# A statically scheduled graph network kernel: new durations, landing times and priorities in the table that orders its steps

### What does this kernel compute?

```python
h = relu(layernorm(x)); x = x + gat(h, adj, W, a_src, a_dst)             # one head, slope 0.2, masked softmax
h = relu(layernorm(x)); x = x + multihead_gat_ffn(h, adj, W_heads, ...)  # 4 heads, elu, output head, elu, FFN, layernorm
h = relu(layernorm(x)); x = x + deg * (h @ Wi.T + b) + adj @ (h @ Wj.T)  # message passing
h = relu(layernorm(x)); x = x + masked_attention(h, adj, Wq, Wk, Wv, Wo) # 8 heads of 32
```

### What was edited?

Every number in the tables that `interleave` reads is replaced, and one entry is new (`gb` has a landing time). Some durations get a second, longer number. Handlers, waits, tiles, banks and the dependence graph are untouched; what each engine does is the same set of instructions in another order.

```diff
-STEPS = {"stats": ("D", 982), "coef": ("G", 1277), ... "lo": ("D", 602), "proj": ("P", 1300), ...
+STEPS = {"stats": ("D", 990, 1075), "coef": ("G", 1300), ... "lo": ("D", 602, 689), "proj": ("P", 1482, 1648), ...
...
-"msg": ("P", 2589) ... "nbr": ("P", 870) ... "q": ("P", 1306), "k": ("P", 1306), "v": ("P", 1306)
+"msg": ("P", 2900, 3043) ... "nbr": ("P", 1025, 1196) ... "q": ("P", 1540, 1685), "k": ("P", 1440, 1645), "v": ("P", 1600, 1688)
...
-HOP = {"PA": 220, "PD": 289, "PG": 224, "AD": 152, "AP": 262, "AG": 170, "DP": 256, "DA": 135, "DG": 155,
-       "GA": 75, "GD": 167}
+HOP = {"PA": 38, "PD": 39, "PG": 60, "AD": 32, "AP": 52, "AG": 60, "DP": 55, "DA": 34, "DG": 60,
+       "GA": 60, "GD": 60}
...
-SET_TIMES = {"adjf": 335, "dots0": 1597, ... "lo1": 1225, "dots1": 1880, "bias": 728, "dots5": 1440, ...
+SET_TIMES = {"adjf": 335, "dots0": 1640, ... "lo1": 1280, "dots1": 2300, "bias": 728, "dots5": 1620, ...
...
-ARRIVE = {"adjf": 4050, "split0": 4780, "dots0": 5510, "bob": 8180, "split1": 16300, "dots1": 19220, "split5": 22860,
-          "dots5": 22860, "bias": 26130}
-ARRIVE_TURN = (4050, 8180, 9020, 9750, 10480, 11930, 11930, 12660)
-ARRIVE_X = (3320, 6230, 6960, 13390)
+ARRIVE = {"adjf": 3900, "split0": 11800, "dots0": 11800, "bob": 15000, "split1": 26900, "dots1": 29300, "split5": 34300,
+          "dots5": 34300, "bias": 40200, "gb": 40200}
+ARRIVE_TURN = (3900, 15000, 15700, 16400, 17500, 19900, 19900, 21300)
+ARRIVE_X = (3150, 12600, 14600, 24000)
...
-FAVOUR = (0, 558512, -116344, -1212)
-URGENT = {"relu": 2010963, "norm": 1852180, "score": 1756731, "x0": 1587505, "pturn": 1271927, ... "gb": -1541588}
-SET_FAVOUR = {"mask": 1558445, "lo5": 537456, ... "split1": -922774, "wlo": -1070377}
+FAVOUR = (424546, 11576943, -1295999, 851239)
+URGENT = {"eturn": 74349300, "leak": 48099651, "q": 38533416, "ks": 38378184, "eT": 37965368, ... "wo": -67111742}
+SET_FAVOUR = {"lo0": 33236618, "whi": 21975311, ... "adjf": -27106941, "cols5": -41400236}
```

More of the change, by code:

```diff
@@ L47 @@
 TURN = {LN0: 0, LN1: 1, LN2: 2, LN3: 3}
-STEPS = {"stats": ("D", 982), "coef": ("G", 1277), "norm": ("A", 986), "turn": ("P", 434), "hi": ("A", 478),
[12 rows of a table removed]
-LONG_STEPS = {("rinv", GATS): (666,), ("proj", 5): (5220,), ("vals", 0): (528,), ("vals", 5): (528,), ("rinv", 0): (314,),
-              ("expo", H1): (716,), ("elu", H1): (1548,), ("coef", LN2): (2651, 1277), ("coef", LN3): (2651, 1277)}
-HOP = {"PA": 220, "PD": 289, "PG": 224, "AD": 152, "AP": 262, "AG": 170, "DP": 256, "DA": 135, "DG": 155,
-       "GA": 75, "GD": 167}
+STEPS = {"stats": ("D", 990, 1075), "coef": ("G", 1300), "norm": ("A", 1000, 1093), "turn": ("P", 434, 600),
[15 rows of a table added]
+LONG_STEPS = {("rinv", GATS): (866, 751), ("proj", 5): (5900, 6053), ("vals", 0): (545, 658), ("vals", 5): (545, 658),
+              ("rinv", 0): (314, 540), ("expo", H1): (716, 833), ("elu", H1): (1560, 1647), ("coef", LN2): (2700, 1300),
+              ("coef", LN3): (2700, 1300)}
+HOP = {"PA": 38, "PD": 39, "PG": 60, "AD": 32, "AP": 52, "AG": 60, "DP": 55, "DA": 34, "DG": 60,
+       "GA": 60, "GD": 60}
 SETUP = -1
@@ L81 @@
 }
-SET_TIMES = {"adjf": 335, "dots0": 1597, "lo0": 675, "mask": 1631, "wlo": 602, "lo1": 1225, "dots1": 1880, "bias": 728,
-             "dots5": 1440, "cols5": 324, "bob": 335, "split0": 520, "whi": 478, "split1": 520, "split5": 520, "wturn": 434,
+SET_TIMES = {"adjf": 335, "dots0": 1640, "lo0": 675, "mask": 1720, "wlo": 650, "lo1": 1280, "dots1": 2300, "bias": 728,
+             "dots5": 1620, "cols5": 324, "bob": 335, "split0": 520, "whi": 478, "split1": 520, "split5": 520, "wturn": 434,
              "bvo": 861, "lo5": 1225}
-STEPS.update({name: (e, SET_TIMES[name]) for e in SET_STEPS for name, _ in SET_STEPS[e]})
@@ L87 @@
-ARRIVE = {"adjf": 4050, "split0": 4780, "dots0": 5510, "bob": 8180, "split1": 16300, "dots1": 19220, "split5": 22860,
-          "dots5": 22860, "bias": 26130}
-ARRIVE_TURN = (4050, 8180, 9020, 9750, 10480, 11930, 11930, 12660)
-ARRIVE_X = (3320, 6230, 6960, 13390)
-ISSUE = {"P": 2, "A": 0, "D": 0, "G": 0}
-FAVOUR = (0, 558512, -116344, -1212)
[L96 to L110, removed]
+STEPS.update({name: (e, SET_TIMES[name], SET_TIMES[name] + 110) for e in SET_STEPS for name, _ in SET_STEPS[e]})
+ARRIVE = {"adjf": 3900, "split0": 11800, "dots0": 11800, "bob": 15000, "split1": 26900, "dots1": 29300, "split5": 34300,
+          "dots5": 34300, "bias": 40200, "gb": 40200}
@@ new lines @@
+ARRIVE_TURN = (3900, 15000, 15700, 16400, 17500, 19900, 19900, 21300)
+ARRIVE_X = (3150, 12600, 14600, 24000)
+ISSUE = {"P": 2, "A": 0, "D": 0, "G": 0}
+FAVOUR = (424546, 11576943, -1295999, 851239)
+URGENT = {"eturn": 74349300, "leak": 48099651, "q": 38533416, "ks": 38378184, "eT": 37965368,
+          "score": 32338770, "ehi": 32261758, "lo": 30844347, "pturn": 30398815, "elo": 29404522,
+          "sd": 27408531, "elu": 24075046, "qs": 23955100, "onorm": 23865672, "spturn": 23846798,
+          "elast": 22538132, "down": 22224056, "ysum": 22130147, "x0": 21904024, "hi": 18696163,
+          "self": 16141097, "pvals": 15618837, "vs": 12354378, "up": 10077350, "pnorm": 9184552,
+          "mhi": 8694197, "k": 8203468, "turn": 7780700, "expo": 6547887, "norm": 6373337,
+          "spvals": 5366032, "edge": 2884446, "mix": 1796958, "x2": 1751959, "stats": -208693,
+          "klo": -1229492, "vals": -1811719, "mlo": -3297617, "rinv": -3659790, "x1": -3663286,
+          "logit": -4803656, "dst": -5191505, "sprob": -7036398, "prob": -9038536, "smax": -11305817,
+          "done": -11632066, "sdp": -13514679, "v": -19664959, "nbr": -19943757, "relu": -19981991,
+          "oturn": -22224297, "proj": -28724825, "coef": -32187257, "msg": -33552518,
+          "gain": -36914543, "gb": -38039394, "smix": -39857448, "qlo": -43116945, "oT": -51253110,
+          "wo": -67111742}
@@ L113, in times @@
+SET_FAVOUR = {"lo0": 33236618, "whi": 21975311, "bvo": 17434257, "dots5": 6888313, "split5": 6162512,
+              "split1": 2237028, "lo5": 1089135, "lo1": -504460, "bob": -2194482, "mask": -5262751,
+              "dots0": -5863500, "wlo": -6089132, "split0": -7178029, "dots1": -12617286,
+              "wturn": -13852328, "bias": -25020258, "adjf": -27106941, "cols5": -41400236}
 def times(step):
```

### Where does the old version spend its time?

One profiled execution on the slowest core, in us unless ns is written; L12 is line 12 of the kernel. 1 busy time (PEld: TensorE's weight loads), 2 busy tenths in 40 slices (PEclk: granted clock), 3 DMA queues, 4 the chain that ended last, 5 costly groups with the idle time before them and its releaser, 6 DMA issues.

```text
span 281.8 us, 5321 instructions; the slowest of 8 cores (276.1 to 281.8 us)
## 1 busy us (share of the span) xinstructions
PE 246.4 (87%) x1729; PEld 212.4 (75%) x1729; DVE 200.8 (71%) x684; ACT 185.4 (66%) x484; POOL 86.7 (31%) x160
## 2 busy tenths in 40 slices
PE   1095888699999778999999997999989999999985
PEld 1084776488888567999889976998777998888763
DVE  1285699989999999998774587869677665445342
ACT  1264896454988878778734564466767767889850
POOL 3041149502024241222674456575333300000000
PEclk9999899889999999999999999999999999999999
DMA  5899830000000000000000000000000000010012
GB/s 134 184 247 337 177 79 0 1 3 0 0 0 3 0 0 3 1 0 2 0 0 2 1 0 2 1 0 2 1 3 0 2 0 2 2 40 2 0 40 74
DMA packets 8247, 9.52 MB, mean 34 GB/s; under 512 B 536, under 2 KB 7708, under 8 KB 8092
## 3 DMA queue, kind: packets, MB, share of 16 engines
q1 hardware_dynamic: 8220, 9.18, 12.2%
HBM read 8.13 MB, written 1.05 MB: 33 GB/s over the span
## 4 chain that ended last, share of the span: by engine, by line
PE 47%; DVE 19%; issue 8%; ACT 8%; DMA 4%; DVEq 4%; SPq 4%; POOL 4%; POOLq 1%; ACTq 0%
PE bankA L1145 8%; PE bankB L1332 7%; PE bankB L1145 7%; PE bankB L1230 6%; PE bankA L1350 4%; DMA X<-in_x 4%; DVE LG L944 4%; SPq L545 3%; DVE LG L935 3%; PE bankB L1370 3%; PE bankB L1243 2%; DVE EL L814 2%; PE bankA L1265 2%; ACT PR L727 2%; DVE PR L981 2%
## 5 line engine op out<-in xcount | busy, mean ns | idle before, releaser
L748 ACT ACTIVATE PT<-bankB 128x512 f32<-128x512 f32 x48 | 26.9, 596 | 12.8 <-PE bankB L1230 12.7
L646 POOL TENSOR_TENSOR QK<-EL,ER 128x256 fp32r<-128x256 f32 x24 | 19.6, 839 | 43.5 <-ACT ER L769 43.5
L1230 PE MATMUL bankB<-ident,PR 128*128 128x128 f32 x192 | 27.5, 278 | 3.9 <-ACT PR L727 1.9
L727 ACT ACTIVATE PR<-LG,NMX 128x256 f32<-128x256 f32 x48 | 23.9, 504 | 6.4 <-DVE NMX L944 6.4
L1230 PEld LDWEIGHTS bankB<-ident,PR 128*128 128x128 f32 x192 | 21.1, 141 | 7.8 <-ACT PR L727 2.4
L944 DVE CUSTOM_DVE_ANT_0 LG<-LG,LK 128x256 f32<-128x256 f32 x48 | 23.5, 532 | 1.0 <-ACT LK L719 0.8
L1332 PE MATMUL bankB<-QK 32*128 32x256 f32 x192 | 24.1, 293 | 0.1
L1332 PEld LDWEIGHTS bankB<-QK 32*128 32x128 f32 x192 | 20.1, 184 | 4.2 <-issue 3.5
L696 ACT ACTIVATE HN<-X,NMR,RS 128x256 f32<-128x256 f32 x32 | 17.5, 594 | 8.3 <-POOL NMR L615 8.1
L610 POOL TENSOR_TENSOR NM<-zero,MV 128x2 f32<-128x2 f32 x20 | 4.6, 231 | 56.4 <-DVE MV L904 56.4
L1083 DVE CUSTOM_DVE_ANT_0 LK<-bankB,mask 128x256 f32<-128x256 f32 x32 | 12.0, 422 | 10.7 <-PE bankB L1332 10.4
(11 more groups left out here) (225 smaller groups left out, 763.2 us busy)
## 6 DMA issues: line engine op xcount, KB each, us to landing
X<-in_x SPq DMA_DIRECT2D x4, 256.0 KB, 10.4
ET<-in_L_gnn_W_heads SPq DMA_DIRECT2D x4, 256.0 KB, 8.4
ET<-in_L_gnn_a_heads SPq DMA_DIRECT2D x1, 1024.0 KB, 12.9
ET<-in_L_gnn_W_out SPq DMA_DIRECT2D x1, 1024.0 KB, 13.4
out_dram<-ET SPq DMA_DIRECT2D x4, 256.0 KB, 2.2
VAL<-in_L_gnn_W SPq DMA_DIRECT2D x1, 512.0 KB, 9.6
LK<-in_adj SPq DMA_DIRECT2D x1, 256.0 KB, 2.9
VAL<-in_L_gnn_W SPq DMA_DIRECT2D x1, 256.0 KB, 4.2
```

What stands on the lines that cost most here:

```text
L646: ins = pool.tensor_tensor(EQ[s][:, c * H1 + e, :], EL[s][:, c, :], ER[s][:, e * K + c, :].bitcast(f32), ALU.subtract)
L727: ins = act.activation(PR[s][:, t, :], LG[s][:, t, :], ACT.Exp, bias=NMX[s][:, t:t + 1], scale=-1.0, accum_out=SUM[g % 2][s][:, t:t + 1])
L748: act.activation(PT[s][:, :, :], two(bank), ACT.Copy).then_inc(pvals_up[s], 1)
L1230: last = pe.transpose(bank[:, j * N + t * P:j * N + (t + 1) * P], PR[s][:, t, j * P:(j + 1) * P], ident[:, :])
```

### What were the times without the change?

| | before |
|---|---|
| median of 3 runs (lowest to highest) | 284.08 us (282.45 to 285.9) |
| span of the profiled execution, slowest core | 281.8 us |
| spans of the 8 cores | 276.1 to 281.8 us |
| TensorE (PE) busy | 246.4 us, 87% |
| VectorE (DVE) busy | 200.8 us, 71% |
| ScalarE (ACT) busy | 185.4 us, 66% |
| GpSimd (POOL) busy | 86.7 us, 31% |

### What was expected?

TensorE was taken to bound the kernel, busy 246.4 of 281.8 us, so an order could only win back idle time: 284.1 - 4 (early) - 2 (84 to 112 us) = 278.1 us, range 272 to 284.5 us.

### Faster or slower?

New time over old: 1.0179, so slower.

| | before | after |
|---|---|---|
| median | 284.33 us (282.45 to 285.9, 4 runs) | 289.19 us (288.38 to 290.32, 4 runs) |
| ratio, 95% interval | | 1.0179 (1.0115 to 1.0243) |
| span of the profiled execution, slowest core | 281.8 us | 288.5 us |
| spans of its 8 cores | 276.1 to 281.8 us | 283.6 to 288.5 us |
| median over the cores of 7 and of 4 runs | 278.8 us | 284.6 us |

(The 278.8 us come from the profiled execution and six later runs of before.)

What follows compares the result with a forecast made beforehand.

Steps and rivals of the forecast that it cites:

- from 112 us to the end: Rest of the span, nearly full of TensorE work: the new order gains nothing there and TensorE's busy time stays unchanged.
- The early part: TensorE's idle 4.0 + 2.4 + 3.7 = 10.1 us after the first stretch: about 4 us expected back.
- The waits named as signs: TensorE waiting 3.7 us for HL and 2.4 us for VAL, taken to show an early order planned for late data.
- one landing time, that of the last X: Last X lands at 24.2 us; old table 13.4, new 24.0: suggests the early order was planned for data 4 to 14 us late.
- The middle: 84 to 112 us: about 2 of TensorE's 4.6 idle us expected back, VectorE being busy 26.7 of 28 us.
- The way to the other side, 288 us: Priorities outweigh remaining chain length; slots bunch or one is left over: 4 us new idle time, early part unchanged, 288 us.

### Why was the prediction wrong?

Forecast were 278.1 us, with a range of 272 to 284.5 us. Measured were 289.19 us where before has 284.33 us.

**The step that failed: from 112 us to the end the new order gives nothing, "nor does its busy time change".** TensorE's busy time did change, and this is the main cause of the outcome. The prediction took the time that a step holds TensorE as a property of the step. It is a property of the pair. A score step (queries by keys, K = 32) costs 0.58 us when the next step is a score step in other rows of the array, 0.82 us when it is one in the same rows, and 0.90 us before most other steps; a smix step (probabilities by values) costs 0.24 us before a smix step in other columns, 0.46 us before one in the same columns, and 0.56 us before other work. The old order had 12 and 9 of the cheap pairs, the new one 5 and 3. With the spturn steps, which transpose the probabilities between the two, score and smix hold TensorE for 57.9 us after and for 52.2 us before: 5.7 us, beside 5.8 us lost in the median over the cores (below: the median core).

Four changes of one thing each bear this out. With TensorE's steps pulled apart by at most 4 places in the kernel before, the median core lost 13.8 us. With some of them brought together in the kernel after, it got back 3.2 us of the 5.8 us (one run). With every engine's order kept as it is in the kernel after, and only the head pairs rotated between slots, so that more of the neighbours read other rows and write other columns, the three kinds of step went from 57.9 to 54.8 us, and the ratio to the kernel before was 1.0012 (0.9979 to 1.0045) where it had been 1.0179 in an earlier series (the kernel after was not run again beside the rotated one); the median core stayed 2.4 us behind that of before. Rotated the other way, the kernel before lost 2.4 us in its median core. The tables, old and new, hold one duration for a score step wherever it stands (646, then 700 ns), so the simulation that orders the steps cannot see this cost.

The Trainium skill, in "TensorE: Matmul & The Clock Gate", Part 3 (packing small matmuls), has matmuls at different tile positions run at the same time in the one array, and its summary table says of small-K matmuls "K=32 single mm = same time as K=128; gain is tile concurrency". The traces here agree with both: one score matmul of 32 rows lasts 291 to 293 ns in either order and a product of 128 rows and as many columns 280 to 312 ns, and eight smix matmuls of 278 ns each cost 0.24 us in all before a smix step in other columns. That it is this concurrency which acts between steps of different slots is the reading that fits. The rotated kernels show that the cost hangs on the rows and columns, not what goes on inside the array.

**The early part: about 4 us were to come back of the 10.1 us of TensorE's idle time between 14 and 56 us.** Mis-sized. The 10.1 us were those of the slowest core; the mean of the 8 cores was 8.4 us, and after it is 8.3 us, so 0.1 us of the 4 us came back. (Another 0.6 us came from the first 14 us, of which the prediction expected nothing.) The waits named as signs did shrink (that for HL from 3.7 to 1.1 us), and others opened: on the slowest core 9.7 us for the small loads of `brow` and `bob` (bias vectors), and later a layer norm that waited on GpSimd behind setup products. The new table has these loads land at 15.0 us. The turn that waits for them began between 11.8 and 18.7 us on the 8 cores, at 18.4 us on core 1 and at 18.7 us on core 3, and these are the two slowest cores of the profiled execution (288.5 and 287.0 us, the others 283.6 to 284.9 us). The prediction had checked one landing time, that of the last X (24.2 us, where the new table says 24.0 us), and taken it as a sign for all. It also put the data at 4 to 14 us later than the old table has them; from one table to the other all but the very first, which hardly moved, move by 6.3 to 14.1 us.

**The middle: about 2 us were to come back of the 4.6 us of idle time between 84 and 112 us.** That happened: idle time there went from 4.6 to 2.4 us in the mean of the cores. It was lost again from 56 to 84 us (0.1 to 1.6 us) and from 140 to 168 us (1.6 to 2.8 us), on which the forecast had counted as full. All in all the new order saves 1.8 us of idle time (29.5 to 27.7 us up to the last matmul) and pays 7.9 us of busy time (245.86 to 253.75 us), net 6.1 us, all as means of the 8 cores.

**The way to the other side, 288 us, came near in its time and not in its cause.** It counted on slots that bunch together in one phase and on 4 us of new idle time in the middle or at the end. From 196 us on idle time fell, from 1.8 to 0.1 us. And bunching would have been good for TensorE: the old order ran three slots in step through attention, and it was pulling such steps apart that cost 13.8 us. That 288 us lay close to the measured time was luck.

What stays open: of the 7.9 us of TensorE's time about 2 us lie outside the three attention kinds, 1.2 us of them in the mixing steps of the graph layers; no run took them apart. How much the late small loads add on the slowest core was not tested by a run either; the median core, which they hold up less, lost 5.8 us all the same. Why pulling the steps apart cost nearly twice the forecast (13.8 us in the median core for 7.3 us) is explained for 2.0 us only.

### What carries over to other kernels?

Before an order is changed on an engine that is full, ask whether its steps cost the same beside any neighbour: compare the busy time of one group of lines, at an unchanged mean of one instruction, and the instructions started in a full stretch. Where small-K or small-M matmuls of independent work items meet, see that they have different row or column positions, for instance by rotating which head each item works on. That costs no instruction, but the rotation has to fit the order: the one chosen for the new order took 3.1 us off the attention steps, and one chosen against the old order added 3.9 us. A scheduler's model needs the cost of the pair, and a landing time with its spread over the cores, or it will trade away what it can't see.

### What did the runs show of the hardware?

- A score step (6 matmuls of 32 rows by 256 columns of data) costs 0.58 us in front of one in different rows, against 0.82 us in front of one in the same rows. In front of other work it costs 0.90 us, so a fitting neighbour hides 0.1 to 0.3 us of it. A step of four 128 x 128 transposes costs 0.57 us in front of a score step against 0.47 us in front of another spturn, in the kernel before.
- The same list of loads, issued in the same order, let the step that waits for `brow` start between 11.8 and 18.7 us on the 8 cores of one execution (kernel after).
- One core alone can be granted a lower clock in the midst of full work. With TensorE's steps pulled apart, core 0 of the profiled execution was granted 0.56 to 0.58 of full speed, so mostly the lower level of 1.2 GHz, for 28 us behind a stretch of 28 us at 1.00 in which it was busy throughout, and started 166 matmuls in them, where core 2 started 255. What lowered it is not known.

The stretches of core 0, then those of core 2:

```profile
252.00:266.00 14.00, 14.00 (x84) 10.72 (x83) 3.89 (x20) 7.76 (x28) 0.00 (x0) 0.58 0.05 18
266.00:280.00 14.00, 14.00 (x82) 10.14 (x81) 3.13 (x15) 6.62 (x20) 0.00 (x0) 0.56 0.01 1
```

```profile
252.00:266.00 14.00, 13.85 (x125) 10.84 (x125) 5.32 (x25) 10.60 (x35) 0.00 (x0) 1.00 0.06 20
266.00:280.00 14.00, 13.75 (x130) 10.83 (x128) 6.45 (x26) 10.37 (x35) 0.00 (x0) 1.00 0.00 1
```
